# A two-layer transformer kernel: the third part of the score maxima and the second residual addition change engine in the first layer

**Trace summary.** The page is one execution under the profiler, slowest core; times in us unless marked ns, Lnnn a source line. Parts: engine busy times, 40 slices in busy tenths (PEclk is TensorE's granted clock), DMA queues, the critical chain, the costliest instruction groups (busy, mean ns, idle before and its releaser), DMA issues. The chain is left out here.

```text
span 1145.9 us, 23007 instructions
## 1 busy us (share of the span) xinstructions
PE 1072.2 (94%) x7400; PEld 929.1 (81%) x7400; DVE 715.4 (62%) x2246; ACT 644.5 (56%) x1504; POOL 641.7 (56%) x774
## 2 busy tenths in 40 slices
PE   4888898788999999999999999999999998999995
PEld 3556676568789999999999999999999876888884
DVE  4787778856565666666666566565665764443345
ACT  3587777847566666565675675666656554111112
POOL 2588888966535634544454463464445665544445
PEclk9798999979999999999999999999999999999998
DMA  7322222010101101101110010110110001101101
GB/s 235 95 79 69 75 77 66 30 56 1 37 1 56 38 2 55 37 0 55 37 42 13 37 55 0 37 55 0 37 55 2 1 1 55 56 28 55 55 1 74
DMA packets 28233, 50.38 MB, mean 44 GB/s; under 512 B 4211, under 2 KB 15361, under 8 KB 27267
## 3 DMA queue, kind: packets, MB, share of 16 engines
q1 hardware_dynamic: 27552, 49.26, 13.2%
q10 hardware_dynamic: 614, 0.29, 0.1%
HBM read 44.10 MB, written 5.24 MB: 43 GB/s over the span
## 5 line engine op out<-in xcount | busy, mean ns | idle before, releaser
L200 PE MATMUL bank<-XT_hi,w_hi 128*128 128x256 f32 x768 | 218.9, 285 | 0.0
L202 PE MATMUL bank<-XT_hi,w_lo 128*128 128x256 f32 x768 | 216.6, 282 | 0.0
L201 PE MATMUL bank<-XT_lo,w_hi 128*128 128x256 f32 x768 | 215.3, 280 | 0.0
L1751 ACT ACTIVATE prob<-prob,neg_max 128x128 f32<-128x128 f32 (+1 forms) x256 | 113.3, 445 | 58.1 <-DVE neg_max L1940 58.1
L200 PEld LDWEIGHTS bank<-XT_hi,w_hi 128*128 128x128 f32 x768 | 144.9, 189 | 0.0
L201 PEld LDWEIGHTS bank<-XT_lo,w_hi 128*128 128x128 f32 x768 | 144.7, 188 | 0.0
L202 PEld LDWEIGHTS bank<-XT_hi,w_lo 128*128 128x128 f32 x768 | 144.6, 188 | 0.0
L2136 POOL TENSOR_SCALAR prob<-prob,row_inv 128x128 f32<-128x128 f32 (+1 forms) x256 | 137.0, 554 | 1.0 <-DVE row_inv L1948 1.0
L2128 POOL TENSOR_TENSOR q_rot<-q_rot,sin 128x512 f32<-128x512 f32 x64 | 82.7, 1293 | 81.9 <-ACT q_rot L1718 81.9
L461 POOL TENSOR_TENSOR prob_lo<-prob,prob_hi 128x768 f16<-128x768 f32 x64 | 105.4, 1648 | 10.9 <-ACT prob_hi L619 10.7
L200 PE MATMUL bank<-wo_hi,oT_hi 128*128 128x512 f32 x256 | 106.4, 416 | 2.8 <-DVE q_sum L1916 2.1
(11 more groups left out here) (197 smaller groups left out, 3226.5 us busy)
## 6 DMA issues: line engine op xcount, KB each, us to landing
ffn_raw<-in_ffn_w_dram SPq DMA_DIRECT2D x11, 768.0 KB, 4.3
wo_raw<-in_wo_dram SPq DMA_DIRECT2D x8, 1024.0 KB, 4.8
w_raw<-in_w_dram SPq DMA_DIRECT2D x7, 1024.0 KB, 5.9
q_aug<-q_bounce SPq DMA_DIRECT2D x48, 128.0 KB, 2.6
w_raw<-in_w_dram SPq DMA_DIRECT2D x7, 512.0 KB, 4.1
q_bounce<-q_stage SPq DMA_DIRECT2D x16, 192.0 KB, 2.1
out_dram<-X SPq DMA_DIRECT2D x8, 256.0 KB, 2.0
X<-in_x_dram SPq DMA_DIRECT2D x3, 512.0 KB, 6.2
```

Source lines behind the costliest of these rows:

```text
L200: pe.matmul(out, lh, rh, start=first, stop=False)
L201: pe.matmul(out, lh, rl, start=False, stop=False)
L202: return pe.matmul(out, ll, rh, start=False, stop=last)
L1751: act.activation(prob[:, h, c0:c1], prob[:, h, c0:c1], ACT.Exp, bias=neg_max[:, h, qb:qb + 1], scale=-1.0, accum_out=row_sum[:, h, qb:qb + ...
```

**Timings so far.**

- time, median of 3 runs: 1141.37 us (1137.56 to 1145.55)
- profiled execution, its own time and its span: 1147.69 us, 1145.9 us
- mean granted TensorE clock: 0.969
- busy over the span: TensorE 94%, VectorE 62%, ScalarE 56%, GpSimd 56%

**Task.**

```python
def _L0_attn_ref(hidden_states, Wq, Wkv, Wo):
    q = (hidden_states @ Wq).reshape(b, s, NUM_HEADS, HEAD_DIM)          # 32 heads of 16
    kv = hidden_states @ Wkv
    k, v = (kv[..., :HEAD_DIM], kv[..., HEAD_DIM:])
    scores = jnp.einsum('bqhd,bkd->bhqk', q, k) * scale
    bias = slopes[:, None, None] * (pos[None, None, :] - pos[None, :, None])
    scores = jnp.where(causal[None, None], scores + bias[None], -jnp.inf)
    attn = jax.nn.softmax(scores, axis=-1)
    return jnp.einsum('bhqk,bkd->bqhd', attn, v).reshape(b, s, h) @ Wo

x = x + _layernorm(_L0_attn_ref(_layernorm(x), ...))      # first residual addition
x = x + _layernorm(_L0_ffn_ref(_layernorm(x), ...))       # second residual addition
x = x + _layernorm(_L1_attn_ref(_layernorm(x), ...))      # second layer: 32 heads of 128, rotary
x = x + _layernorm(_L1_ffn_ref(_layernorm(x), ...))       # SwiGLU
```

**Patch.** The third part of the maxima is made by VectorE, directly behind its other two operations on them (`dve_max`), where GpSimd made it in the next odd step. The second residual addition (x + the normalised feed-forward output) of the first three batches is made by VectorE in steps 7 and 11 of a batch (6 and 10 in the last), where GpSimd made it in steps 6 and 11 (6 and 10 in the last); the first residual additions, and those of the last batch, stay on GpSimd. GpSimd makes the third part of the fourth query tile in step 2 instead of step 1, and SyncE sends it in step 3 instead of step 2, behind the maxima of that step and behind the third tile's reading back.

```diff
--- before.py
+++ after.py
@@ -329,6 +329,9 @@
 
     def n4_steps(b):
         return (4, 8) if b == NB else (4, 9)
+
+    def x2_steps(b):
+        return (6, 10) if b == NB else (7, 11)
 
     def oT_before(i):
 
@@ -375,8 +378,9 @@
             if within(b) and s == 1:
                 send_q(sp, b, 2)
             if within(b) and s == 2:
+                place_q(sp, b, 2)
+            if within(b) and s == 3:
                 send_q(sp, b, 3)
-                place_q(sp, b, 2)
             if within(b) and s == 5:
                 place_q(sp, b, 3)
             ahead["sync"](sp, b, s)
@@ -449,10 +453,6 @@
         pl.wait_ge(q_mid, b * JT + j + 1)
         pl.tensor_tensor(q_stage[j % 2][:, 2, :], q_rest[j % 2][:, :], q_stage[j % 2][:, 1, :], ALU.subtract).then_inc(q_lo, 1)
 
-    def pool_max(pl, g):
-        pl.wait_ge(nm_split, 3 * g + 3)
-        pl.tensor_tensor(nm_rows[:, g % 2, 2, :], nm_rest[:, g % 2, :], nm_rows[:, g % 2, 1, :], ALU.subtract).then_inc(nm_out, 1)
-
     def pool_prob_lo(pl, p):
 
         pl.wait_ge(hi_out, p + 1)
@@ -470,10 +470,10 @@
                          o_inv[:, g % 2, :, :].rearrange("p t (h a) -> p t h a", a=1).to_broadcast([P, BT, 4, HD0]), ALU.mult)\
           .then_inc(o_norm, 1)
 
-    def pool_add(pl, b, t, norm, done):
-
-        pl.wait_ge(norm.normed, b * BT + t + 1)
-        pl.tensor_tensor(xrow(b, t), xrow(b, t), y[:, t, :], ALU.add).then_inc(done, 1)
+    def residual_add(engine, b, t, norm, done):
+
+        engine.wait_ge(norm.normed, b * BT + t + 1)
+        engine.tensor_tensor(xrow(b, t), xrow(b, t), y[:, t, :], ALU.add).then_inc(done, 1)
 
     def pool_wo_lo(pl, k):
         pl.wait_ge(w_hi, 1 + JT + k + 1)
@@ -485,8 +485,6 @@
 
     def pool_step(pl, i):
         b, s = divmod(i, PAIRS)
-        if i >= 3 and i % 2 == 1 and i // 2 <= GROUPS:
-            pool_max(pl, i // 2 - 1)
         if finishing(b - 2) and s == 0:
             ln2.inverse(pl, (b - 2) * BT + 1, minus_half)
         if finishing(b - 2) and s == 3:
@@ -500,21 +498,19 @@
         if finishing(b - 1) and s == 15:
             ln3.inverse(pl, (b - 1) * BT, minus_half)
         if finishing(b - 1) and s == 14:
-            pool_add(pl, b - 1, 0, ln2, x1_done)
+            residual_add(pl, b - 1, 0, ln2, x1_done)
         if finishing(b - 2) and s == 1:
-            pool_add(pl, b - 2, 1, ln2, x1_done)
+            residual_add(pl, b - 2, 1, ln2, x1_done)
         if 0 <= i - LT - 1 < STEPS:
             pool_prob_lo(pl, i - LT - 1)
         if i >= LV + 2 and (i - LV) % 2 == 0 and (i - LV) // 2 <= GROUPS:
             pool_normalise(pl, (i - LV) // 2 - 1)
-        if finishing(b - 2) and s - 2 in n4_steps(b):
-            pool_add(pl, b - 2, n4_steps(b).index(s - 2), ln4, x2_done)
         if within(b + 1) and s == 9:
             pool_v(pl, b + 1)
         if within(b + 1) and s in (10, 11):
             pool_q_lo(pl, b + 1, s - 10)
-        if within(b) and s in (0, 1):
-            pool_q_lo(pl, b, 2 + s)
+        if within(b) and s in (0, 2):
+            pool_q_lo(pl, b, 2 + s // 2)
         if b == 0 and s in (2, 4, 6, 8):
             pool_wo_lo(pl, s // 2 - 1)
         if b == 1 and s in (2, 4, 6, 8):
@@ -799,6 +795,8 @@
         if g >= 2:
             dve.wait_ge(nm_out, g - 1)
         dve.tensor_tensor(nm_rest[:, g % 2, :], raw, high, ALU.subtract).then_inc(nm_split, 1)
+        dve.wait_ge(nm_split, 3 * g + 3)
+        dve.tensor_tensor(nm_rows[:, g % 2, 2, :], nm_rest[:, g % 2, :], mid, ALU.subtract).then_inc(nm_out, 1)
 
     def dve_o(dve, g):
 
@@ -887,6 +885,8 @@
             dve_oT(dve, b, 0)
         if norm is not None:
             norm.moments(dve, n)
+        if finishing(b - 2) and s in x2_steps(b):
+            residual_add(dve, b - 2, x2_steps(b).index(s), ln4, x2_done)
         if finishing(b - 1) and s == 14:
             dve_n3(dve, b - 1, 0)
             ln3.moments(dve, (b - 1) * BT)
@@ -1225,8 +1225,8 @@
             pe_ffn(pe, last, t, half)
 
     tail = {"pool_n2": inverse(ln2), "pool_n3": inverse(ln3), "pool_n4": inverse(ln4),
-            "pool_x1": lambda pl, t: pool_add(pl, last, t, ln2, x1_done),
-            "pool_x2": lambda pl, t: pool_add(pl, last, t, ln4, x2_done),
+            "pool_x1": lambda pl, t: residual_add(pl, last, t, ln2, x1_done),
+            "pool_x2": lambda pl, t: residual_add(pl, last, t, ln4, x2_done),
             "act_wo_out": lambda act, t: act_wo_out(act, last, t), "act_x1T": lambda act, t: act_x1T(act, last, t),
             "act_ffn_out": lambda act, t: act_ffn_out(act, last, t),
             "act_a2": lambda act, t: act_a2(act, last, t), "act_a3": lambda act, t: act_a3(act, last, t),
```

**Predicted.** TensorE sets the pace, with first-layer gaps and none from 340 us; about 8 us of waits won against perhaps 4 us lost, net 4: 1141.4 - 4 = 1137.4 us; forecast 1137.5 us, range 1129 to 1147.

**Outcome.** Slower: a run takes 1.2% more time than it did.

The changed kernel takes 1154.97 us (median of 4 runs, 1151.77 to 1160.59), the kernel before beside it 1141.16 us. The ratio is 1.0117, 95% interval 1.0084 to 1.0149: 13.8 us slower between the medians. The profiled execution took 1160.59 us with a span of 1158.8 us; its mean granted clock is 0.968, as in the profiled execution of the kernel before (0.969), so the clock is not what parts these two spans, 1145.9 and 1158.8 us.

The account below looks back on a forecast made before the run.

Parts of the forecast that it names:

- the price of the moved operation: On VectorE, 32 third-part operations at about 0.28 us, about 0.31 us each with the start behind their own predecessor.
- the addition: On VectorE, six second residual additions at about 0.69 us each, within 14 us of added work; on GpSimd 1.32 us each.
- the counter-case: VectorE is the tighter engine in each step, so each of 32 added operations reaches the scores: 9.9 us against 5 won, 1147 us.
- additions that stand waiting for ScalarE: Slow side: an addition on VectorE waits at the front of its queue for ScalarE's normalisation; no size of its own given.
- The gains: TensorE's waits in the first layer shrink through earlier maxima and GpSimd's relief: together about 8 us won.
- the maxima's rows: TensorE's waits on these rows: maxima leave one step earlier without the GpSimd hop, so most of 5.5 us goes.
- the normalised output: TensorE's waits on it: GpSimd's relief should take half of the 4.3 us.
- the low probabilities: TensorE's waits on them: GpSimd's relief should take half of the 3.2 us.
- the waits for the masks: Score products wait on VectorE's masks, 7.4 us in 16 places; growth perhaps 4 us, with additions in other evictions' way.

**Why the prediction was wrong.**

Forecast was 1137.5 us, 4 us faster than before, with a range up to 1147; measured was 1154.97 us, 1.17% slower and outside the range.

**Main cause.** The operation that makes the third part of the maxima reads both of its inputs from SBUF. On VectorE it stood still until the GpSimd instruction running at its start had ended: 22 of its 32 executions were stretched and ended 138 to 145 ns after that instruction. The 32 took 25.8 us (278 to 1744 ns each) where they would have taken 8.9 us, and each stands in VectorE's queue ahead of the next step's mask operations (directly ahead in 8 of them), on which TensorE's next score product waits. With the rest left in PSUM, so that one input only came from SBUF, all 32 took 0.28 us at the same place, TensorE's waits for the masks went from 14.5 back to 7.7 us, and the kernel went from 1.0117 to 1.0022 times the kernel before, about 11 us of the 13.8. With only the third part moved to VectorE and the rest in PSUM nothing was lost (0.999 times the kernel before); with only that moved and two inputs in SBUF 0.76% was.

**The step that failed: the price of the moved operation.** The prediction put 0.31 us on each, 9.9 us in all, where 0.81 us on average was measured, 25.8 us in all. It took the price from the row of the second operation on the maxima (279 ns). That row has the right shape and the right types but the wrong source: its `bank` is in PSUM. Its own mirror in the sum was the addition, priced at 0.69 us from a row of the second layer whose inputs are both in SBUF, but beside which GpSimd had little left to do: of that row's 64 executions 34 started with nothing running on GpSimd, two beside an operation on one column, and 28 beside one with at most 0.17 us left. Measured were 0.68 to 1.94 us in the changed kernel, 6.3 us for the six instead of 4.1. The trace of the kernel before had a row that gave the warning, in the last steps of the same pipeline, with duration minimum/median/maximum in ns:

```profile
L1894 DVE TENSOR_TENSOR w_lo<-w_raw,w_hi x6: 680/885/2757, 224.7 to 245.9; 128x512 fp32r<-128x512 f32 x6
```

An operation with both inputs in SBUF and one fixed shape that takes 0.68 us once and 2.76 us another time, on an engine whose subtractions with one input in PSUM spread by at most 54 ns in the first layer (372 to 426 ns at the widest), is waiting for something that no semaphore shows. The trace bears it out: the one of 2.76 us began with 0.57 us left of a GpSimd instruction and ran through the next one too.

**Where the counter-case went.** The way to the slow side was named, that each of the 32 operations reaches the scores, and priced at 1147 us with 9.9 us for them (1141.4 + 9.9 - 5 is 1146.3 us; the rest was for additions that stand waiting for ScalarE, and VectorE sat idle for 0.0 us ahead of its six additions). The place was right, the reason was not: moved alone with one input in PSUM, the same 32 operations in the same queue cost nothing (0.999, 0.9967 to 1.0013). VectorE had the room for the work; it had none for the standstill. With the two SBUF inputs that same move alone cost 0.76% (0.51 to 1.01).

**The gains, term by term.** About 8 us were to be won. The waits of TensorE for the maxima's rows fell by 3.5 us (5.5 to 2.0), most of the 5.5 as forecast; those for the normalised output by 1.7 us (4.3 to 2.6), near the half that was forecast; those for the low probabilities, of which half was to go, didn't fall (3.2 to 3.4). Together 5 us. On the other side the waits for the masks alone grew by 7.1 us, where 4 us were put on them and all other evictions, and those for what VectorE evicts behind them grew too: the low part of the turned output from 3.7 to 6.3 us, the low part of the turned input from 2.3 to 3.8 us, the inverse of the output's sums from 1.2 to 2.6 us. In sum TensorE waited 10 us more.

**The other parts.** The second residual additions moved alone cost 0.26% (0.04 to 0.47). The six took 10.6 us there, stretched by the same standstill, one of them to 4.6 us. TensorE's waits for the inverse of the output's sums, which VectorE makes behind these additions, rose from 1.2 to 5.9 us, and 4.8 us of that are two waits that end right behind the additions of 4.63 and 2.37 us. So the trace speaks for the standstill; a run with these additions and without it was not made. The fourth query tile a step later, alone, changed nothing (1.0011, 0.9981 to 1.004). The three parts alone (0.76%, 0.26% and 0.11%) add up to 1.13%, the whole change measured 1.17%, so there is no sign of an interaction beyond the intervals.

**What to carry to other kernels.**

When an operation moves from GpSimd to VectorE, look where its inputs are, not only at its shape: with two inputs in SBUF its price is its own duration plus what is left of GpSimd's running instruction, here up to 1.5 us on an operation of 0.28 us. GpSimd was busy for 76% of the time from 40 to 220 us in the changed kernel, and 22 of 32 operations were stretched. Take the price from a row with the same sources and a busy neighbour, and read minimum and maximum beside the mean. Where the intermediate can stay in PSUM, the standstill is gone, but TensorE then has to wait for the bank: 4.2 us in five places here, where it was 1.2 us with the intermediate in SBUF. Another way would be to put such an operation behind the instruction that TensorE waits for; that placing was not run here.

**What the runs showed of the hardware.**

- The standstill has a constant tail. The 8 x 128 operation ends 138 to 145 ns after GpSimd's in the changed kernel, and runs 278 ns alone; the 128 x 512 addition, there and with the additions alone moved, ends 546 to 552 ns after, and runs 682 ns alone. A reading of this, an estimate from the differences: in both about 0.14 us of the operation's own time lies ahead of the standstill. It would explain why a GpSimd instruction that ended within that time cost nothing.
- Waiting can outlast one instruction: in the kernel with the additions alone moved, one of 0.68 us lasted 4.63 us through four GpSimd instructions that followed each other closely. The page "SBUF — State Buffer" of the Trainium skill, section "Summary: rules for kernel authors", has the one that issues second wait until the first finishes; this run shows it waiting through the next three as well, and here the measurement decides. It is not so each time: in the changed kernel an addition of 1.67 us got its turn when the first GpSimd instruction ended, though the next one's record had begun 33 ns before that. What decides was not found.
- The contention costs GpSimd little on average and much in single cases: its low half of the probabilities went from a mean of 1648 ns before to 1668 ns in the changed kernel, the longest from 1752 to 2371 ns. That one began 0.19 us ahead of an addition on VectorE, which was not stretched (GpSimd, then VectorE):

```profile
156.26 2.37 POOL L461 TENSOR_TENSOR prob_lo<-prob,prob_hi 128x768 f16<-128x768 f32 x1 [0.99 <-ACT prob_hi L615]
```

```profile
156.44 0.68 DVE L476 TENSOR_TENSOR X<-X,y 128x512 f32<-128x512 f32 x1
```
